# Transforming and quantizing four slots behind the convolution, between its halves, with six v buffers

## The diff under test

LAG = 4 is the number of slots by which transforming and quantizing come after the convolution of the same pair; before it was 2. Both move from the end of the slot to its middle: on TensorE between the halves of the convolution, on ACT behind the copy of the weights and ahead of the read of the convolution. There are six v buffers for four, and the offset of the semaphores' counts grows to 6. POOL's adds, VectorE's transposes out and the stores follow: the transposes out come at i-6 and i-5 of a duo's step where they came at i-4 and i-3, and SyncE stores duo d-3 where it stored d-2.

```diff
@@ -30,7 +30,9 @@
 PART2 = 64
 KQ = PART2 + NQ
 KG = 112
-OFF = 4
+OFF = 6
+LAG = 4
+NV = 6
 LEAD = PS + 28
 CHUNK = 8
 
@@ -132,7 +134,7 @@
         s0 = [sb(f"s0{i}", [P, NCB + 1, LANES]) for i in range(2)]
         s1 = [sb(f"s1{i}", [P, NCB, LANES]) for i in range(2)]
         xs = [sb(f"xs{i}", [P, 2, 4 * W]) for i in range(2)]
-        v = [sb(f"v{i}", [P, 2, NB]) for i in range(4)]
+        v = [sb(f"v{i}", [P, 2, NB]) for i in range(NV)]
         xq = [sb(f"xq{i}", [P, 2, NB], I8) for i in range(2)]
         squares = sb("squares", [P, 2, NB], BF16)
         xf = sb("xf", [P, 2, NB])
@@ -323,7 +325,7 @@
                 if halo and par:
                     load_halo(sp, d // 2 + 2, hpar)
                 if store:
-                    store_duo(d - 2, par)
+                    store_duo(d - 3, 1 - par)
                 if halo and par:
                     load_edges(sp, d // 2 + 2, hpar)
 
@@ -332,8 +334,8 @@
             load_stat(EARLY, 0)
 
             stat_end = DUOS - LEAD // 2 - 1
-            for d in range(DUOS + 2):
-                step(d, d % 4, store=(d > 1), stat=(d < stat_end), load=(d + 2 < DUOS), halo=(d + 4 < DUOS))
+            for d in range(DUOS + 3):
+                step(d, d % 4, store=(d > 2), stat=(d < stat_end), load=(d + 2 < DUOS), halo=(d + 4 < DUOS))
             for par in range(2):
                 sp.wait_ge(out_sent[par], 16 * NOUT * (DUOS // 2 + 1))
 
@@ -383,7 +385,7 @@
                 nc.gpsimd.tensor_copy(xf[64:128, 1, :], xq[i % 2][0:64, 1, :])
                 nc.gpsimd.tensor_copy(xf[0:64, 1, :], xq[i % 2][64:128, 1, :]).then_inc(xf_ready, 1)
                 pool.wait_ge(xf_ready, i + 1)
-                nc.gpsimd.tensor_tensor(v[i % 4][:, :, :], v[i % 4][:, :, :], xf[:, :, :], ALU.add)\
+                nc.gpsimd.tensor_tensor(v[i % NV][:, :, :], v[i % NV][:, :, :], xf[:, :, :], ALU.add)\
                   .then_inc(add_done, 1)
 
             def mlp(m, part):
@@ -401,13 +403,13 @@
 
             mlp(0, 3)
             mlp(0, 5)
-            for e in range(3):
+            for e in range(4):
                 edges(e)
-            for e in range(1, DUOS + 1):
-                add(2 * e - 2)
+            for e in range(2, DUOS + 2):
+                add(2 * e - 4)
                 if e + 2 < DUOS:
                     edges(e + 2)
-                add(2 * e - 1)
+                add(2 * e - 3)
                 if e // DS + 1 < B:
                     for part in POOL_MLP.get(e % DS, ()):
                         mlp(e // DS + 1, part)
@@ -515,13 +517,13 @@
                 pe.matmul(ps_small[:, 0:8], avg[:, :], mom[e % 2][:, :, :, :].rearrange("p s u c -> p (s u c)"),
                           start=True, stop=True).then_inc(gmom_product, 1)
 
-            def transform(i, buf):
+            def transform(i):
                 pe.wait_ge(v_ready, cn(i, 1))
                 pe.wait_ge(xq_ready, n(i - 1))
                 for ch in range(2):
                     for half in range(2):
                         rows, to = 64 * half, 64 * (half ^ ch)
-                        last = pe.matmul(ps_x[to:to + 64, ch, :], dct[rows:rows + 64, :], v[buf][rows:rows + 64, ch, :],
+                        last = pe.matmul(ps_x[to:to + 64, ch, :], dct[rows:rows + 64, :], v[i % NV][rows:rows + 64, ch, :],
                                          start=True, stop=True)
                     last.then_inc(x_done, 1)
 
@@ -534,6 +536,8 @@
                 if ahead or k < PS - CHUNK:
                     weights(m, chunk, k % CHUNK, job)
                 conv(i, k, 0)
+                if i >= LAG:
+                    transform(i - LAG)
                 if extra_job(k, ahead):
                     if k % CHUNK == HALO_AT:
                         halo_weights(m, chunk, job + 1)
@@ -542,8 +546,6 @@
                 conv(i, k, 1)
                 if k % 2 == 0 and i > 1:
                     group_moments(i // 2 - 1, b + 1, PE_MLP.get(k // 2, ()) if ahead else ())
-                if i > 1:
-                    transform(i - 2, (k - 2) % 4)
 
             pe.wait_ge(consts_in, 16 * CONSTS)
             pe.wait_ge(params_in, 16 * PARAMS)
@@ -566,8 +568,8 @@
             for i in range(PAIRS):
                 step(i // PS, i % PS)
             group_moments(DUOS - 1, B, ())
-            transform(PAIRS - 2, 2)
-            transform(PAIRS - 1, 3)
+            for i in range(PAIRS - LAG, PAIRS):
+                transform(i)
 
         @block.scalar
         def _(act):
@@ -613,11 +615,11 @@
                 i, sums = PS * b + k, mom[k // 2 % 2]
                 act.wait_ge(conv_done, n(i))
                 if ch == 0:
-                    act.wait_ge(o_ready, n(i - 4))
+                    act.wait_ge(o_ready, n(i - NV))
                     if k == 0:
                         act.wait_ge(c0_ready, b + 1)
                 at = b % 2 * C + 2 * k + ch
-                nc.scalar.activation(v[k % 4][:, ch, :], ps_conv[k % 2][:, ch, :], ACT.Identity, bias=c0[:, at:at + 1],
+                nc.scalar.activation(v[i % NV][:, ch, :], ps_conv[k % 2][:, ch, :], ACT.Identity, bias=c0[:, at:at + 1],
                                      accum_out=sums[:, 0, k % 2, ch:ch + 1]).then_inc(v_ready, 1)
 
             def square_conv(b, k):
@@ -655,6 +657,8 @@
                 chunk = (k // CHUNK + 1) % 4
                 if ahead or k < PS - CHUNK:
                     keep_weights(chunk, k % CHUNK, job)
+                if i >= LAG:
+                    quantize(i - LAG)
                 if extra_job(k, ahead):
                     if k % CHUNK == HALO_AT:
                         keep_halo(chunk, job + 1)
@@ -666,8 +670,6 @@
                     if i > 1:
                         deviation(i // 2 - 1)
                     square_conv(b, k)
-                if i > 1:
-                    quantize(i - 2)
                 if k % 2 == 1:
                     square_conv(b, k)
                     if ahead:
@@ -708,8 +710,8 @@
             for i in range(PAIRS):
                 step(i // PS, i % PS)
             deviation(DUOS - 1)
-            quantize(PAIRS - 2)
-            quantize(PAIRS - 1)
+            for i in range(PAIRS - LAG, PAIRS):
+                quantize(i)
 
         @block.vector
         def _(dve):
@@ -859,7 +861,7 @@
                 dve.wait_ge(add_done, n(i))
                 if u == 0:
                     dve.wait_ge(out_sent[par], i // 4 * (16 * NOUT) + 16 * NOUT)
-                src = v[i % 4][:, :, :].rearrange("p k (c a) -> p c k a", a=16)
+                src = v[i % NV][:, :, :].rearrange("p k (c a) -> p c k a", a=16)
                 to = ot[par][:, u, :].rearrange("p (r c o) -> p c r o", r=4, o=8)
                 v_.transpose(to, src).then_inc(o_ready, 1)
 
@@ -868,14 +870,14 @@
                 patches(i + 1)
                 if i + LEAD < PAIRS:
                     stats(i + LEAD)
-                if e > 1:
-                    rows_out(i - 4)
+                if i >= LAG + 2:
+                    rows_out(i - LAG - 2)
                 if i + LEAD < PAIRS:
                     stats(i + LEAD + 1)
                 if e > 0:
                     moments(e - 1)
-                if e > 1:
-                    rows_out(i - 3)
+                if i >= LAG + 1:
+                    rows_out(i - LAG - 1)
                 if b < B - 1:
                     for part in DVE_BANK_MLP.get(h, ()):
                         mlp(b + 1, part)
@@ -913,10 +915,9 @@
                 stats(j)
             for e in range(DUOS):
                 step(e)
-            rows_out(PAIRS - 4)
             moments(DUOS - 1)
             scale_and_bias(DUOS - 1)
-            for i in range(PAIRS - 3, PAIRS):
+            for i in range(PAIRS - LAG - 2, PAIRS):
                 rows_out(i)
```

## The computation

```python
def _L0_conv_ref(x, w1, b1, w2, b2):
    pooled = jnp.mean(x, axis=(2, 3))
    hdn = jax.nn.gelu(pooled @ w1 + b1, approximate=False)
    weights = jax.nn.sigmoid(hdn @ w2 + b2).reshape(b * c, 1, K, K)          # K = 7
    xp = jnp.pad(x, ((0, 0), (0, 0), (PAD, PAD), (PAD, PAD)), mode='reflect')  # PAD = 3
    out = conv_general_dilated(xp, weights, feature_group_count=b * c, ...)

def _L1_conv_ref(x, q_table, is_encoder):
    X = jnp.einsum('ij,ncpjqk,lk->ncpiql', D, xb, D)    # 8 x 8 blocks
    X = jnp.round(X / q)
    X = jnp.clip(X, -128, 127)
    return X.reshape(N, C, H, W)

x = x + _L0_conv_ref(_gn(x), w1, b1, w2, b2)    # _gn: mean and variance over 2 channels x 256 x 256
x = x + _L1_conv_ref(_gn(x), q_table, 1)
```

## Where the time went without the edit

| what | value |
|---|---|
| three runs | 3856.0, 3858.49, 3862.28 us (median 3858.49) |
| profiled execution | 3853.51 us, span of the core 3851.4 us |
| mean granted TensorE clock | 0.953 |
| TensorE (PE) busy | 3126.0 us, 81% |
| VectorE (DVE) busy | 2862.3 us, 74% |
| ScalarE (ACT) busy | 2666.2 us, 69% |
| GpSimd (POOL) busy | 2536.5 us, 66% |
| chain of work that ended last, by engine | POOL 39%, ACT 24%, PE 16%, DVE 12%, issue 4%, DMA 1% |
| DMA | 914.46 MB, mean 237 GB/s; the main queue's packets took 88.0% of 16 engines' span |

### Profiler output for the unedited kernel

How to read it: one execution, slowest core, us unless ns; L and a number is a source line. 1 busy time by engine, 2 the same in 40 slices (tenths; PEclk the granted TensorE clock), 3 DMA queues, 4 the chain that set the end, 5 groups by cost and what they waited for, 6 DMA issues and landing times.

```text
span 3851.4 us, 98510 instructions
## 1 busy us (share of the span) xinstructions
PE 3126.0 (81%) x37248; PEld 980.1 (25%) x37248; DVE 2862.3 (74%) x5621; ACT 2666.2 (69%) x6432; POOL 2536.5 (66%) x4147
## 2 busy tenths in 40 slices
PE   1788888887888878888888888888888888888886
PEld 1222222222222222222222222222222222222221
DVE  5877777777777777877778777777778777766555
ACT  0577776777767777777777767777777777767765
POOL 0376766667666666767667676676666667666666
PEclk9999999999999999999999999999999999999998
DMA  9889989899998999989999999999989899887775
GB/s 292 242 245 249 247 243 249 240 254 245 241 247 237 257 246 242 244 239 257 239 253 244 240 249 243 249 246 249 243 239 255 236 253 248 237 197 172 178 181 131
DMA packets 322687, 914.46 MB, mean 237 GB/s; under 512 B 57478, under 2 KB 94454, under 8 KB 322199
## 3 DMA queue, kind: packets, MB, share of 16 engines
q1 hardware_dynamic: 315992, 902.51, 88.0%
q10 hardware_dynamic: 6223, 5.65, 0.7%
HBM read 639.52 MB, written 268.44 MB: 236 GB/s over the span
## 4 chain that ended last, share of the span: by engine, by line
POOL 39%; ACT 24%; PE 16%; DVE 12%; issue 4%; DMA 1%; SPq 0%; POOLq 0%; ACTq 0%
POOL v L386 20%; PE ps_conv L488 12%; ACT xq L649 10%; ACT squares L628 6%; POOL xf L384 5%; POOL xf L383 5%; POOL xf L381 5%; ACT v L620 5%; DVE ot L864 5%; PE ps_gen L474 2%; ACT wm L604 2%; DVE vr L845 2%; ACT var L638 1%; PE ps_x L524 1%; DMA xs<-in_x 1%
## 5 line engine op out<-in xcount | busy, mean ns | idle before, releaser
L488 PE MATMUL ps_conv<-s,wm 64*32 64x512 f32 x24576 | 2097.5, 625 | 71.1 <-DVE s L832 33.9
L386 POOL TENSOR_TENSOR v<-v,xf 128x1024 f32<-128x1024 f32 x512 | 1212.4, 2368 | 41.5
L488 PE MATMUL ps_conv<-s,wh 64*32 64x512 f32 x4096 | 1130.8, 630 | 0.0
L620 ACT ACTIVATE v<-ps_conv,c 128x512 f32<-128x512 f32 x1024 | 695.2, 685 | 599.1 <-PE ps_conv L488 476.8
L381 POOL CAST xf<-xq 128x512 f32<-128x512 int8 x512 | 314.1, 613 | 1084.5 <-ACT xq L649 1084.1
L864 DVE STREAM_TRANSPOSE ot<-v 128x1024 f32<-128x1024 f32 x512 | 632.4, 1235 | 410.8 <-POOL v L386 410.8
L649 ACT ACTIVATE xq<-ps_x,bias,sc 128x1024 int8<-128x1024 f32 x512 | 618.0, 1207 | 283.3 <-DVE bias L854 274.8
L825 DVE STREAM_TRANSPOSE s<-xt 128x992 f32<-128x992 f32 x512 | 611.8, 1195 | 267.1 <-PE ps_conv L488 266.9
L488 PEld LDWEIGHTS ps_conv<-s,wm 64*32 64x32 f32 x24576 | 476.9, 109 | 1158.0 <-issue 724.9
L524 PE MATMUL ps_x<-v,dct 64*64 64x512 f32 x4096 | 573.1, 630 | 194.1 <-ACT xq L649 194.1
L628 ACT ACTIVATE squares<-ps_conv,c 128x512 bf16<-128x512 f32 x1024 | 692.8, 687 | 0.0
(11 more groups left out here) (117 smaller groups left out, 2230.5 us busy)
## 6 DMA issues: line engine op xcount, KB each, us to landing
out<-ot SPq DMA_DIRECT2D x1024, 256.0 KB, 6.1
xt<-in_x SPq DMA_DIRECT2D x1016, 256.0 KB, 5.0
xs<-in_x SPq DMA_DIRECT2D x242, 1024.0 KB, 9.0
ht<-in_x SPq DMA_DIRECT2D x504, 120.0 KB, 8.7
ht<-in_x SPq DMA_DIRECT2D x504, 60.0 KB, 8.8
ot<-in_x SPq DMA_DIRECT2D x14, 1024.0 KB, 8.4
ht<-in_x SPq DMA_DIRECT2D x756, 8.0 KB
xt<-in_x ACTq DMA_DIRECT2D x8, 256.0 KB, 8.4
```

What stands on the lines that cost most here:

```text
L386: nc.gpsimd.tensor_tensor(v[i % 4][:, :, :], v[i % 4][:, :, :], xf[:, :, :], ALU.add)\
L488: return pe.matmul(ps_conv[par][32 * m:32 * m + 32, ch, :], lhs[64 * half:64 * half + 64, :], rhs[64 * half:64 * half + 64, :, 16 * ch:16 ...
L620: nc.scalar.activation(v[k % 4][:, ch, :], ps_conv[k % 2][:, ch, :], ACT.Identity, bias=c0[:, at:at + 1], accum_out=sums[:, 0, k % 2, ch:c ...
```

## On the chip

The changed kernel took 3701.31 us, median of 3 runs (3693.92 to 3718.65), against 3858.49 us: a ratio of 0.96 with a 95% interval of 0.9546 to 0.9654, some 157 us less. The profiled execution's span is 3691.9 us at a mean granted clock of 0.953, as before.

A forecast was written before the change was run, and what follows sets the result against it. A loop of waits was taken to bound the old kernel, transfers the changed one: 100 us of start, 3050 to 3115 of stretch and 458 of end sum to 3608 to 3673, taken as 3630 us, range 3530 to 3750.

The forecast's parts named there:

- the waits for fresh statistics and for the add leave the path by lag and buffers: POOL, VectorE, TensorE: four slots behind and six v buffers remove waits of 1084.1, 410.8 and 194.1 us from the path.
- TensorE, rid of its waits, could start a slot every 6.2 us: TensorE: slots start every 5.51 or 6.02 us without waits, taken as 6.2 with halo and select jobs.
- The transform delays the second half by 1.09 us: TensorE, mid-slot: delay of 1.09 us; with ACT's new order half a per cent more, 3880 us if transfers stay at 0.92.
- The transfers: DMA engines, while statistics are loaded: they become the limit, their share rising from 0.92 to 0.96 to 0.98.
- 458 foreseen: Last 500 us, DMA share 0.80: 68 slots at 6.3 us and some 30 us of end make 458 us.
- The long stretch: From 100 to 3350 us, while statistics are loaded: 3250 us become 3050 to 3115 at DMA share 0.96 to 0.98.
- the forecast's sum of 3608 to 3673 us: Whole kernel: 100 us of start, 3050 to 3115 of transfer-limited stretch and 458 of end; 3630 us taken.
- The danger that the quantizing ahead of the read on ACT costs time: ACT: with the transform's delay it costs half a per cent, 3880 us if transfers stay at 0.92; slower had 0.06.

## Looking back

### Why the prediction was right in its direction, and where its sum was off

The forecast was 3630 us with a range of 3530 to 3750 and a chance of 0.89 for faster; measured were 3701.31 us. Direction and range held, the point lies 71 us low. That the time lies in the range is in part luck: the gain came for the larger part from a place in ACT's order that the forecast had counted as a cost, and a loop that it did not have took some of it back.

**The main cause of the gain** is ACT's order. The old kernel quantized a pair at the end of the slot, behind the read of the newly convolved pair and its wait for TensorE. POOL's add, VectorE's transpose out, the next scale and bias behind that on VectorE, and the next quantizing followed one another, and the copy of the weights that TensorE needs stood behind the quantizing on ACT. The chain that ended last in the old kernel shows this loop (v: add, ot: transpose out, xq: quantizing, wm: weights, ps_x: transform; start us, us, what):

```profile
2001.41 2.37 POOL v L386
...
2003.81 1.25 DVE ot L864
...
2005.72 0.23 DVE bias L854
...
2005.97 1.21 ACT xq L649
2007.18 0.50 ACT wm L604
...
2008.56 2.91 PE ps_conv L488 x28
2011.47 1.69 PE ps_x L524 x8
```

The next quantizing follows at 2013.27 us. With the quantizing four slots behind and ahead of that read, it hangs on no fresh convolution and no fresh statistics. With that place on ACT, and the transform at the end of the slot before, the kernel took 3620.95 us; with the lag and the six buffers, but transform and quantizing both at the slot's end, 3787.89 us. So 167 us hang on when ACT quantizes, the transform being done by then. VectorE's wait for the add is 410.8 us before the change, 242.9 us with lag and buffers alone and 16.8 us with ACT's place.

**The step that the waits for fresh statistics and for the add leave the path by lag and buffers** was right only in part. The prediction ascribed all of the gain to the lag and the six buffers, and counted the move to the middle of the slot as a cost alone. Six buffers alone took 3857.48 us, no change. Lag and buffers at the slot's end brought 69 of the 157 us, eight buffers there 91. The rest needs the quantizing ahead of the read of the convolution; quantizing it ahead of the squares alone, still behind that read, took 3794.11 us.

**The step that TensorE, rid of its waits, could start a slot every 6.2 us, so that the transfers become the limit,** is the one that failed. It summed each engine's work against the transfers and did not walk the loop that was left: second half of the convolution, read by ACT, deviation, scale_and_bias on VectorE, patches, next convolution. Nobody needs the scale that early any more, but in VectorE's order the patches of the next duo still stood behind it, and TensorE waited 355.0 us for patches (33.9 us before). With the patches put ahead of scale_and_bias, and of the parts of the weight chain behind it, the kernel took 3629.02 us and that wait was 21.6 us. The 72 us of this edit alone are as large as the miss.

**"The transform delays the second half by 1.09 us"** was named as a danger and left out of the sum. It lies in that same loop, since the second half of the convolution ends the loop's TensorE part. With the transform put back behind the second half, at the end of the slot before, the kernel was 80 us faster than with the whole change. That two edits at two different links of the loop each gain 72 to 80 us, and each cuts the wait for patches (to 21.6 and 81.7 us), is what shows the loop. The second edit also took ACT's wait for the transform from 480.4 to 6.9 us; what that brings of the 80 us was not separated.

**The transfers** were sized nearly right, but were one limit of two. The forecast took a DMA share of 0.96 to 0.98 from 0.92; the steady windows after the change show 0.96 to 0.97, at 256 GB/s for 246. The last load of statistics was issued at 3250 us, so the stretch from 100 us on took 3150 us, where the forecast had 3050 to 3115; the end took the other 442 of the 3691.9 us, for 458 foreseen. The long stretch is thus the term of the sum that was too small. Part of that is its length: in the kernel before the last such load was issued at 3380 us, not at 3350, and 3280 x 246 / 256 = 3152 us. A sum by transfers alone thus comes near the time, and yet leaving the second pair of each duo unstored, 134 of the 914 MB, saved only 92 us (3609.18 us) with the wait for patches still 304.3 us; both edits together, less stored and patches first, took 3511.86 us. Transfers and the loop hold the kernel at nearly the same level, and taking away either frees only the room up to the other. Where the loop was loosened and all transfers were kept, the kernel came to the forecast's sum of 3608 to 3673 us: 3629.02 us with the patches first, at a DMA share of 0.96 to 0.97, and 3620.95 us with the transform put back, at 0.97 to 0.98.

**The danger that the quantizing ahead of the read on ACT costs time** did not come about. ACT waits 480.4 us for the transform there, but the quantizing is done before the second half of the convolution is: at one place it ran from 2021.15 us for 1.20 us, and the read began at 2022.91 us. Over the whole run ACT still waited for the convolution at its read in 442 of 512 slots.

Not tried is the transform at the slot's end together with the patches ahead of scale_and_bias, nor a move of the patches ahead of scale_and_bias or of the weight chain's parts alone. The figures above are differences of medians, and the executions of one kernel spread over 5 to 27 us (25 us for the changed kernel), so the 72 and 80 us are not known to better than some 20. How the gain of ACT's place divides between the earlier add and the freed order on ACT was not separated further.

### What to carry to other kernels

When a lag takes a stage off the path, walk the next loop through every engine's own order, link by link, before summing busy times: work that nobody needs soon (here the scale and bias) may still stand ahead of work that the bottleneck waits for. Move a delayed stage to where its engine waits for nothing new, ahead of the wait for the fresh result, but keep it out of a span whose end releases the next turn of the loop (here between the halves of the convolution). Six buffers for four without the lag bought nothing (3857.48 us); with the lag at the slot's end eight for six bought 21 us.

### What the runs showed of the hardware that was not expected

VectorE's small operations of scale_and_bias were held up by POOL's add. The group of its second step (vr), after the change, on VectorE (busy us, mean ns, idle before):

```profile
L847 DVE SCALAR_TENSOR_TENSOR vr<-var,r 128x2 f32<-128x2 f32 x256 | 228.8, 894 | 8.7
```

Before the change the same group took 74.9 us, 293 ns each. The timeline of the changed kernel shows what it stood behind:

```profile
2024.43 2.36 POOL L388 TENSOR_TENSOR v<-v,xf 128x1024 f32<-128x1024 f32 x1
...
2025.33 0.17 DVE L845 RECIPROCAL r<-std 128x2 f32<-128x2 f32 x1 [0.83 <-ACT std L644]
...
2025.53 1.28 DVE L847 SCALAR_TENSOR_TENSOR vr<-var,r 128x2 f32<-128x2 f32 x1
...
2026.84 0.16 DVE L850 SCALAR_TENSOR_TENSOR vrr<-vr,r 128x2 f32<-128x2 f32 x1
```

The add on POOL ends at 2026.79 us, and the step on two tensors ends 0.02 us later, while the reciprocal of one tensor ran in 0.17 us beside the add. Of the 256 steps of this group 199 took over 0.3 us, and 167 of those ended within 0.06 us of the end of an add that had begun before them. The Trainium skill, "SBUF — State Buffer", section "SBUF: two separate sides", says that an operation of VectorE with two inputs in SBUF and a GpSimd operation that reads SBUF exclude each other for a whole instruction; the trace agrees. The change moved POOL's adds so that they meet these steps; with the patches ahead of scale_and_bias the group is back at 292 ns. VectorE's busy time rose by 303 us in all (2862.3 to 3165.5 us), 154 of them in this group and 105 in the three such steps behind it, so a longer busy time can be a wait in disguise. These steps lie in the loop that was left, so the held time is a part of what TensorE waited for patches.

After some waits TensorE ran at half the clock for a while. Three windows of the changed kernel, the first two a first half of the convolution behind a wait of 3.60 us and one of 1.58 us, the last a second half with little idle time before it:

```profile
2001.10:2004.50 3.40, 3.40 (x28) 0.60 (x28) 3.40 (x7) 0.68 (x2) 3.21 (x12) 0.50 0.42 153
...
2017.00:2019.60 2.60, 2.60 (x28) 0.40 (x12) 2.60 (x6) 1.30 (x5) 2.50 (x2) 0.50 0.90 352
2021.00:2022.80 1.80, 1.80 (x29) 0.40 (x27) 1.20 (x3) 1.20 (x1) 0.39 (x1) 1.00 1.04 250
```

A granted clock of 0.50 is the lower of the two levels, 1.2 for 2.4 GHz. In the chain the first half took 3.38 us behind the wait of 1.58 us, and the next duo's 1.94 us, though it stood behind a longer wait of 2.56 us: from 2031.5 to 2033.3 us the granted clock was 1.00. So not every wait was followed by the lower clock, and the length of the wait alone does not tell which; what decides is not shown here. Over the whole run it made no difference between the kernels: the mean granted clock is 0.953 before and after, and a matmul of the convolution (its wm group) took 625 ns before and 624 ns after.
